# A four-layer graph network: x loaded in both layouts, first layer without GpSimd additions, row-bound pairs on GpSimd

**Profile.** The page is one execution under the profiler, slowest core; times in us unless marked ns, Lnnn a source line. Parts: engine busy times, 40 slices in busy tenths (PEclk is TensorE's granted clock), DMA queues, the critical chain, the costliest instruction groups (busy, mean ns, idle before and its releaser), DMA issues.

```text
span 881.1 us, 14098 instructions
## 1 busy us (share of the span) xinstructions
PE 791.9 (90%) x4074; PEld 579.9 (66%) x4074; DVE 656.8 (75%) x1697; ACT 539.7 (61%) x1071; POOL 236.0 (27%) x274
## 2 busy tenths in 40 slices
PE   5889999999999999997749999997898899899875
PEld 2656766766666668883349899996675665666542
DVE  1747876877869766776866777645889999999982
ACT  5956776777767765558303443433676677767661
POOL 1322112021120000004011111111646565655651
PEclk9989999999999999998959999997699999999998
DMA  9310000000000000000000000000001001100001
GB/s 316 150 48 25 1 25 24 0 24 0 0 0 1 0 1 0 0 1 0 0 1 1 25 24 0 0 1 25 1 1 49 24 32 40 48 12 36 24 19 30
DMA packets 21956, 22.20 MB, mean 25 GB/s; under 512 B 1056, under 2 KB 18848, under 8 KB 21920
## 3 DMA queue, kind: packets, MB, share of 16 engines
q1 hardware_dynamic: 21920, 21.77, 7.3%
HBM read 13.38 MB, written 4.19 MB: 20 GB/s over the span
## 4 chain that ended last, share of the span: by engine, by line
PE 33%; DVE 17%; issue 10%; ACT 2%; POOL 1%; DVEq 0%; ACTq 0%; POOLq 0%
PE psS L808 7%; PE psS L852 5%; PE psO L285 4%; PE psS L837 3%; PE psT L266 3%; DVE arena L523 2%; DVE arena L517 2%; PE psO L895 2%; PE psB L895 2%; DVE arena L558 2%; PE psS L858 1%; DVE stats L564 1%; DVE stats L1102 1%; ACT arena L406 1%; PE psT L818 1%
## 5 line engine op out<-in xcount | busy, mean ns | idle before, releaser
L285 PE MATMUL psO<-arena 128*128 128x512 f32 x512 | 240.6, 596 | 0.8 <-ACT arena L447 0.8
L436 ACT COPY arena<-psT 128x512 f32<-128x512 f32 x256 | 138.1, 590 | 97.2 <-PE psT L266 97.1
L266 PE MATMUL psT<-ident,arena 128*128 128x128 f32 x1024 | 140.0, 281 | 28.8 <-ACT arena L406 28.1
L406 ACT ACTIVATE arena<-arena,negmax 128x1024 f32<-128x1024 f32 x128 | 148.6, 1161 | 24.4 <-DVE negmax L534 18.2
L266 PEld LDWEIGHTS psT<-ident,arena 128*128 128x128 f32 x1024 | 120.1, 145 | 55.5 <-issue 27.2
L772 POOL TENSOR_SCALAR arena<-arena,scol 128x1024 f32<-128x1024 f32 x64 | 111.1, 1736 | 109.6 <-DVE small L517 109.0
L285 PEld LDWEIGHTS psO<-arena 128*128 128x128 f32 x512 | 88.9, 192 | 68.7 <-issue 68.6
L503 DVE SCALAR_TENSOR_TENSOR arena<-psS,G 128x1024 f32<-128x1024 f32 x64 | 77.9, 1217 | 29.2 <-PE psS L233 28.2
L523 DVE SCALAR_TENSOR_TENSOR arena<-arena,scol 128x1024 f32<-128x1024 f32 x64 | 85.9, 1342 | 1.5 <-POOL arena L772 1.5
L509 DVE CUSTOM_DVE_ANT_0 arena<-psS,arena 128x1024 f32<-128x1024 f32 x64 | 78.4, 1225 | 11.1 <-DVE arena L503 9.7
L517 DVE CUSTOM_DVE_ANT_0 arena<-psS,G 128x1024 f32<-128x1024 f32 x64 | 77.9, 1218 | 5.2 <-PE psT L266 2.4
(11 more groups left out here) (149 smaller groups left out, 1238.0 us busy)
## 6 DMA issues: line engine op xcount, KB each, us to landing
arena<-x_dram SPq DMA_DIRECT2D x8, 512.0 KB, 3.6
X<-adj_dram SPq DMA_DIRECT2D x4, 1024.0 KB, 10.0
X<-adjt_dram SPq DMA_DIRECT2D x4, 1024.0 KB, 8.9
arena<-X SPq DMA_DIRECT2D x8, 512.0 KB, 2.9
out_dram<-arena SPq DMA_DIRECT2D x16, 256.0 KB, 2.3
wl2S<-wl_dram SPq DMA_DIRECT2D x1, 192.0 KB, 8.9
w<-w_dram SPq DMA_DIRECT2D x2, 64.0 KB, 7.3
w1tS<-w1t_dram SPq DMA_DIRECT2D x1, 128.0 KB, 10.4
```

The costliest lines, as they stand in the source:

```text
L266: tr = nc.tensor.transpose(psT[half][:, m * P:(m + 1) * P], T[:, tile % 4, blk * P:(blk + 1) * P], ident[:])
L285: mm = nc.tensor.matmul(psO[:], hN[:, q, m, :], PT[:, hq, m, :], start=(m == 0), stop=(m == NT - 1))
L406: nc.scalar.activation(T[:, r % 4, :], T[:, r % 4, :], ACT.Exp, bias=negmax[:, i:i + 1], scale=-1.0 if L == 3 else 1.0, accum_out=sums[:, ...
L436: nc.scalar.copy(PT[:, hq, half * HT:(half + 1) * HT, j * P:(j + 1) * P], v4(psT[half][:])).then_inc(A["pt_done"], 1)
```

**Old kernel.**

| what | value |
|---|---|
| time, median of 3 runs | 881.87 us (881.27 to 883.66) |
| profiled execution: time, span | 882.77 us, 881.1 us |
| busy of the span: PE, DVE, ACT, POOL | 90%, 75%, 61%, 27% |
| layer 0, 110 to 330 us (220 us): PE, DVE, ACT, POOL busy | 218.81, 169.17, 158.21, 30.64 us |
| layer 3, 640 to 840 us (200 us): PE, DVE, ACT, POOL busy | 181.64, 186.65, 142.30, 117.38 us |
| granted clock of PE in both stretches | 1.00 |
| start: first transpose of x, w0 scaled, first product with w0 | 4.63, 6.47, 8.27 us |

**Computes.**

```python
# layer 0
h = jnp.einsum('bnc,cd->bnd', inputs, W) + b_lin
scores = jnp.einsum('bnd,bmd->bnm', h, h) * graph[None, :, :]
scores = jnp.where(scores == 0.0, NEG, scores)
attention = jax.nn.softmax(scores, axis=2)
out = jnp.einsum('bnm,bmd->bnd', attention, h) + b
# layer 3
Wh = jnp.einsum('bnf,fo->bno', h, W)
s1, s2 = Wh @ a1, Wh @ a2
e = s1[:, :, None] + s2[:, None, :]
e = jnp.where(e >= 0, e, ALPHA * e)
e = jnp.where(adj_matrix[None] == 0, -jnp.inf, e)
attention = jax.nn.softmax(e, axis=-1)
h_prime = jnp.einsum('bij,bjo->bio', attention, Wh)
# kernel(): before and after each
x = _layernorm(x + _L0_gnn_ref(x, ...), axis=-1)
...
x = _layernorm(x + _L3_gnn_ref(x, ...), axis=-1)
```

**Change tried.**

- x is given to the kernel a second time, transposed (`xt`); layer 0 loads that into `xtS` and multiplies it directly, and the eight transposes of x per batch and the two ScalarE copies out of PSUM are gone.
- ScalarE writes h with both biases (`b_lin` + `b`) into `xT` directly from psB; DVE takes the low part from that; `h_sum` and `x_bias` on GpSimd are gone, and the residual x is loaded into X by DMA.
- In layer 3 the bound of each pair of rows moves from DVE to GpSimd, before the operation that makes U of the odd row; the clamp goes into the start value of the minimum in L517.

```diff
@@ PE, layer 0
                         if r == 1 and k.nxt:
-                            pe.wait_ge(A["xt_ok"], b * 2 + 3)
+                            pe.wait_ge(A["hn_ok"] if L == 0 else A["xt_ok"], b * 2 + 2 if L == 0 else b * 2 + 3)
...
-                    if r in (0, 2):
+                    if L == 3 and r in (0, 2):
...
-                        nc.tensor.matmul(psB[:], w0[:], xT[:, (r - 3) * HN:(r - 2) * HN],
+                        nc.tensor.matmul(psB[:], w0[:], xtS[:, 1 - p, (r - 3) * HN:(r - 2) * HN],
                                          start=True, stop=True).then_inc(A["ht_ps"], 1)
@@ ScalarE
-                if r in (0, 2):
+                if L == 3 and r in (0, 2):
...
                     nc.scalar.activation(FR[:, 1 - p, 0, (r - 3) * HN:(r - 2) * HN], psB[:], ACT.Identity,
                                          bias=blin).then_inc(A["hi_ok"], 1)
...
+                    nc.scalar.activation(xT[:, (r - 3) * HN:(r - 2) * HN], psB[:], ACT.Identity,
+                                         bias=bsum).then_inc(h32_ok, 1)
@@ DVE
-                        nc.vector.tensor_tensor_reduce(t_now, psS[p][:], G[:, r, :], 1.0, 3e38, ALU.add, ALU.min,
+                        nc.vector.tensor_tensor_reduce(t_now, psS[p][:], G[:, r, :], 1.0, CLAMP, ALU.add, ALU.min,
                                                        small[:, 0, r:r + 1]).then_inc(A["mask_done"], 1)
...
-                        if r % 2:
-                            pair, turn = slice(r - 1, r + 1), b * HT + r // 2 + 1
-                            dve.wait_ge(A["mask_done"], s + 1)
-                            nc.vector.scalar_tensor_tensor(small[:, 1, pair], small[:, 0, pair], CLAMP,
-                                                           scol[:, p, pair, 0], ALU.min,
-                                                           ALU.add).then_inc(A["zero_done"], 1)
-                            dve.wait_ge(A["zero_done"], turn)
-                            nc.vector.scalar_tensor_tensor(negmax[:, i - 1:i + 1], small[:, 1, pair], 0.2,
-                                                           small[:, 1, pair], ALU.mult, ALU.min).then_inc(A["nm_ok"], 1)
...
-                        nc.vector.scalar_tensor_tensor(FR[:, 1 - p, 1, cs], psB[:], blin,
-                                                       FR[:, 1 - p, 0, cs].bitcast(F32), ALU.add,
+                        dve.wait_ge(h32_ok, b * 2 + r - 1)
+                        nc.vector.scalar_tensor_tensor(FR[:, 1 - p, 1, cs], xT[:, cs], b0c,
+                                                       FR[:, 1 - p, 0, cs].bitcast(F32), ALU.subtract,
                                                        ALU.subtract).then_inc(A["lo_ok"], 1)
@@ DMA queue, layer 0
-                    sp.wait_ge(A0["xt_ps"], k.b * 2)
-                    sp.wait_ge(A0["xb_ok"], k.b)
-                    sp.dma_start(xs[:, 1 - k.p], xin[:, bass.ds((k.b + 1) * NT, NT), :]).then_inc(
+                    sp.wait_ge(A0["ht_ps"], k.b * 2)
+                    sp.dma_start(xtS[:, 1 - k.p], xtin[:, bass.ds((k.b + 1) * N, N)]).then_inc(
                         A0["x_in"][1 - k.p], 16)
+                if k.cur:
+                    if k.index == 0:
+                        sp.wait_ge(at_cast, NT)
+                    else:
+                        sp.wait_ge(xr_in, k.b * 16)
+                    sp.dma_start(v4(xall(k.b)), xin[:, bass.ds(k.b * NT, NT), :]).then_inc(xr_in, 16)
@@ GpSimd, layer 0
-            def h_sum(k, q):
...
-            def x_bias(b, par):
...
@@ GpSimd, layer 3
                         alone(pool)
+                        if r % 2:
+                            pair, turn, i = slice(r - 1, r + 1), k.b * HT + r // 2 + 1, k.p * NT + r
+                            nc.gpsimd.tensor_tensor(small[:, 1, pair], small[:, 0, pair], scol[:, k.p, pair, 0],
+                                                    ALU.add).then_inc(A3["zero_done"], 1)
+                            pool.wait_ge(A3["zero_done"], turn)
+                            alone(pool)
+                            for j in range(2):
+                                nm = nc.gpsimd.tensor_scalar(negmax[:, i - 1 + j:i + j], small[:, 1, r - 1 + j:r + j],
+                                                             0.2, small[:, 1, r - 1 + j:r + j], ALU.mult, ALU.min)
+                            nm.then_inc(A3["nm_ok"], 1)
                         nc.gpsimd.tensor_scalar(U[:, r % 2, :], T[:, r % 4, :], 0.2, scol[:, k.p, r, 1:2],
                                                 ALU.mult, ALU.add).then_inc(A3["u_ok"], 1)
```

More of the change, by code:

```diff
@@ L13 @@
 BIG = 1e30
-NCONST = 8
+NCONST = 7
 CLAMP = 1e20
@@ L84, in graph_layers @@
         w3t = sb("w3tS", [P, C])
-        bias0, bias2 = sb("bias0", [P, C]), sb("bias2", [P, C])
+        bias2 = sb("bias2", [P, C])
         cols = sb("cols", [P, 12])
@@ L110, in graph_layers @@
         bnst2 = bnst[:].rearrange("p h a b -> p (h a b)")
+        xtin = a["xt"]
         xin = a["x"].rearrange("b (t p) c -> p (b t) c", p=P)
@@ L116, in graph_layers @@
         xs = region(0, 8).rearrange("p (q t c) -> p q t c", q=2, c=C)
+        xtS = region(0, 8).rearrange("p (q n) -> p q n", q=2)
         xT = region(8, 4)
@@ L133, in graph_layers @@
         xb2 = region(64, 8).rearrange("p (q t c) -> p q t c", q=2, c=C)
-        blin, b1c, g1c, be1c, b2c, g2c, be2c = (
-            cols[:, 0:1], cols[:, 1:3], cols[:, 3:5], cols[:, 5:7], cols[:, 7:8], cols[:, 8:9], cols[:, 9:10])
+        blin, b0c, b1c, g1c, be1c, b2c, g2c, be2c, bsum = (
+            cols[:, 0:1], cols[:, 1:2], cols[:, 2:4], cols[:, 4:6], cols[:, 6:8], cols[:, 8:9], cols[:, 9:10],
+            cols[:, 10:11], cols[:, 11:12])
         def ps(name, shape):
@@ L151, in graph_layers @@
         at_in = [sem(f"at_in{i}") for i in range(4)]
-        gate, w0_in, w0_ok, w1_ok, dblk_ok, lower_ok, aghi_ok, aglo_ok = (
-            sem(n) for n in ("gate", "w0_in", "w0_ok", "w1_ok", "dblk_ok", "lower_ok", "aghi_ok", "aglo_ok"))
+        gate, w0_in, w0_ok, bsum_ok, xr_in, w1_ok, dblk_ok, lower_ok, aghi_ok, aglo_ok = (
+            sem(n) for n in ("gate", "w0_in", "w0_ok", "bsum_ok", "xr_in", "w1_ok", "dblk_ok", "lower_ok", "aghi_ok", "aglo_ok"))
         diag_ok, dg_ok, dg_l, dg_ln, dg_step, dinv_ok, db_ps, dinvb_ok = (
@@ L170, in att_semaphores @@
             names = ("scores_done mask_done zero_done w_done exp_done tr_done pt_done pv_done ot_done back_done "
-                     "bn_done lnexp_done newt_done norm_done xt_ps xt_ok ht_ps hi_ok lo_ok hn_ps hn_ok xb_ok u_ok "
+                     "bn_done lnexp_done newt_done norm_done xt_ps xt_ok ht_ps hi_ok lo_ok hn_ps hn_ok u_ok "
                      "s_ps s_ok sb_ps nm_ok rs_ok mv_ok l_ok newt_step y0_ok").split()
@@ L307, in body @@
                         elif k.nxt:
-                            pe.wait_ge(A["lo_ok"] if L == 0 else A["s_ok"], b * 2 + 4 if L == 0 else b + 2)
+                            pe.wait_ge(h32_ok if L == 0 else A["s_ok"], b * 2 + 4 if L == 0 else b + 2)
                         else:
@@ L333, in body @@
                         if r == 3:
-                            pe.wait_ge(A["xt_ok"], b * 2 + 4)
-                        else:
-                            pe.wait_ge(A["lo_ok"], b * 2 + 3)
-                        nc.tensor.matmul(psB[:], w0[:], xT[:, (r - 3) * HN:(r - 2) * HN],
+                            pe.wait_ge(A["x_in"][1 - p], (k.n + (1 if p else 0)) * 16 + 16)
+                            if k.prev:
+                                pe.wait_ge(A["y0_ok"], b * 2 - 1)
+                            elif k.cur:
+                                pe.wait_ge(A["hn_ok"], b * 2 + 2)
+                        else:
+                            pe.wait_ge(h32_ok, b * 2 + 3)
+                        nc.tensor.matmul(psB[:], w0[:], xtS[:, 1 - p, (r - 3) * HN:(r - 2) * HN],
                                          start=True, stop=True).then_inc(A["ht_ps"], 1)
@@ L347, in body @@
                         if L == 0:
-                            pe.wait_ge(h32_ok, b * 2 + r - 3)
+                            pe.wait_ge(h32_ok, b * 2 + 4)
                         if r == 7:
@@ L379, in aux @@
                                          bias=blin).then_inc(A["hi_ok"], 1)
+                    if cur is False and r == 3:
+                        act.wait_ge(bsum_ok, 1)
+                    nc.scalar.activation(xT[:, (r - 3) * HN:(r - 2) * HN], psB[:], ACT.Identity,
+                                         bias=bsum).then_inc(h32_ok, 1)
                 if L == 3 and r == 3:
@@ L524, in body @@
                                                        U[:, rl % 2, :], ALU.add, ALU.min).then_inc(A["w_done"], 1)
-                    if L == 3 and k.cur:
-                        if r % 2:
-                            pair, turn = slice(r - 1, r + 1), b * HT + r // 2 + 1
-                            dve.wait_ge(A["mask_done"], s + 1)
```

(34 more changed lines are left out.)

**Predicted.** The prediction took PE to bound the first layer and DVE the last. From 881.9 us it subtracted 9 (7 from transposes, 2 from the start) and 13 for the last layer, giving 860 us, range 848 to 873.

**Outcome.** New time over old: 0.9722, so faster.

The kernel takes 858.0 us (857.41 to 858.77, 4 runs) where the one before took 882.64 us on the same chip: a ratio of 0.9722, 95% interval [0.9705, 0.974], 24.6 us less. The profiled executions have spans of 857.0 and 881.1 us.

The account below looks back on a forecast made before the run.

Parts of the forecast that it names:

- DVE sets the pace of layer 3: Last layer, 640 to 840 us: DVE, busy 186.7 of 200 us, sets the pace, about 33.3 us a batch; minus 13 us.
- The small operation was mostly waiting for GpSimd: Layer 3: the 0.88 us DVE operation ends together with the GpSimd operation beside it, so was mostly waiting for that.
- GpSimd's longer way to U: Layer 3: about 1.1 us more on GpSimd before U of odd rows; 2.8 us a batch lost again, 1.8 kept.
- Eight transposes a batch hold PE for 0.44 us a group: Layer 0: two groups of four x transposes dropped per batch, about 0.44 us of PE each; sixteen groups give 7 us.
- The start gives 2 us: Start of layer 0: the first product no longer waits for transposes and copies; another 2 us gained.
- The additions on GpSimd had slack: Layer 0: the GpSimd additions had slack; residual x by DMA takes 3 us, with steps of over 4 us to spare.
- The way to slower: Layer 3: small GpSimd operations held up beside DVE's, 0.9 us each; 28 us lost against 9 saved, 900 us; slower 0.05.

**Why the prediction was right, and where it was only lucky.**

The forecast was 860 us (848 to 873), 9 us from layer 0 and 13 us from layer 3; measured were 858.0 us, and 11 and 13.9 us with each half of the change made alone (871.16 and 868.34 us against 882.2). The main cause in layer 3 is that DVE, which set its pace, was relieved of two small operations per pair of rows, 30.5 us in all, about 13 of which reached the end, 10.7 of them at equal clock of PE. In layer 0 there are two causes. PE has less work, 5.2 us by the lengths of batches 1 to 6. And one wait of PE for x, with the lower clock around it, is gone: it had made batch 1 some 6.8 us longer (44.1 us against 36.5 now, 0.9 of that transposes).

- **DVE sets the pace of layer 3.** Right. With a quarter of the products of exponentials and h left out in layer 3 of the kernel before (PE busy 179.2 instead of 199.4 us in a stretch of 220) it took 878.4 us, only 3 less. The length of a batch was misread, though: the forecast put it at 33.3 us; the masks (DVE's first operation on each tile), 63 distances in 239.6 us, give 30.4.
- **The small operation was mostly waiting for GpSimd.** Right: in 27 of 32 pairs it ended together with GpSimd's operation. Placed where GpSimd was idle it took 161 ns instead of 773. But that alone brought 2.9 us, none in five of ten executions and 5 to 6 in the others, since 10.1 us of hold-up moved to a small operation of the refinement (the last small operations of the layer normalisation), and DVE then waited for PE.
- **GpSimd's longer way to U, the 0.2 times a tile that DVE needs, gives 2.8 us a batch back, 1.8 are kept.** The difference came out (masks 3.80 us apart before, 3.62 after, 1.5 us a batch), by two errors that cancel: 3.8 us a batch left DVE, not 4.6, and 2.2 came back, not 2.8. The trace shows the stalls: DVE waits 12.7 us for U instead of 1.5, and is held up 5 us more in the operation that uses it. The explanation is incomplete. With the bound left out of the kernel altogether these waits vanished and the time was 861.6 us, not less: DVE waited for PE and in the refinement instead. GpSimd's waits alone are not what keeps layer 3 from going faster now. It also took some luck: 2.6 of the 13.3 us came with a shorter stretch at PE's lower clock at the start of layer 3 (20.4 us instead of 27.4), which the forecast did not consider and no run explains.
- **Eight transposes a batch hold PE for 0.44 us a group, 7 us in sixteen groups.** The price of a group was right (0.43 us, 0.87 us a batch of layer 0), the count was not: the start and batch 0 are not bound by PE, so batches 2 to 6 gave 4.3 us, batch 1 another 0.9.
- **The start gives 2 us.** Wrong. DVE's first scores came 2.6 us earlier, but batch 1 began at 47.7 us as before: ScalarE waited 2.9 us for the adjacency matrix and was busy without a gap from there on.
- **The additions on GpSimd had slack.** This is the step that failed, and it failed to the good side. The first of them held a buffer until 54 us, so x for batch 2 came late, at 58.3 us; PE was idle for 3.55 us, and its granted clock was 0.62 and 0.53 in the 8 us around and after. Batch 1 took 44.1 us and takes 36.5 now. With nothing but that late load taken away the kernel took 877.75 instead of 881.7 us, and batch 1 took 37.8. In the changed kernel x of batch 2 is hardly earlier, but PE needs it three steps later. With the transposes put back, unread, x landed at 57.3 us, PE waited 2.59 us for it, and the kernel took 869.85 us: to need x later is part of the gain.
- **The way to slower: GpSimd's small operations are held up, 0.9 us each.** The hold-up is real, but mostly for the first of three (1.04 us in 25 of 32 pairs instead of 0.20; the other two take 0.29 us and were held up in 7 of 64 cases), and while it lasts DVE is at work.

The wrong sizes in layer 0 have opposite signs (some 4 us too much, 7 us left out), and together they hide in a range of 25 us.

**What to carry to other kernels.**

When DVE and GpSimd work side by side, read the duration of a small DVE operation against its own minimum, and see what ends with it: 773 ns on average where 160 are possible was a wait for GpSimd. Removing it in one place may only move it to the next small operation with two inputs in SBUF, so look at where the two engines meet afterwards, and at what the bottleneck engine waits for next. List the length of every batch, not one in the middle: one batch 7.7 us longer than it is now was worth more than a saving of 0.87 us in each of five others. And before two traces are compared, see how long PE's clock was at its lower level in each, and whether each trace is of a typical execution: the same layer took 256.8 and 259.5 us.

**What the runs showed of the hardware that was not expected.**

- A wait of PE costs more than itself: 3.55 us of idle time, with a granted clock of 0.62 and 0.53 in the two stretches of 4 us from 56 us on; the batch was 7.7 us longer than its counterpart after the change, 0.87 of which were transposes.
- A GpSimd operation on 128x2 elements took 0.20 us, or 1.04 us and then ended with DVE's operation, in 25 of 32 pairs; GpSimd's 1.13 us operation on 128x1024 elements lasted 1.95 us in the same way.
- A group of four transposes occupies 0.76 us of the row of weight loads and costs 0.43: without the group, too, the next load came 0.43 us behind the one before it.
- Less work was not faster: without the bound of the softmax the kernel took 861.6 us (859.3 to 866.0), with it 858.0.
- The same code of layer 3 took 256.8 us with PE's clock at its lower level for 20.4 us at its start, and 259.5 us with 27.2 us of it.
